# A graph network's neighbour layer: the high one-hot and its weighted copies with the column innermost

### What does this kernel compute?

```python
def _L1_gnn_ref(feat, edge_src, edge_dst, edge_weight, W_neigh, W_self, b_self):
    msg = feat[edge_src] * edge_weight[:, None]
    neigh_sum = jax.ops.segment_sum(msg, edge_dst, num_segments=n)
    deg = jax.ops.segment_sum(jnp.ones_like(edge_weight), edge_dst, num_segments=n)
    h_neigh = neigh_sum / jnp.maximum(deg, 1.0)[:, None]
    h_neigh = h_neigh @ W_neigh.T
    return feat @ W_self.T + b_self + h_neigh
...
x = _layernorm(x + _L1_gnn_ref(x, src, dst, edge_weight, L1_gnn_W_neigh, L1_gnn_W_self, L1_gnn_b_self), axis=-1)
```

### What was edited?

The high one-hot and its weighted copies lie as (tile j, column c) with c innermost, where they lay as (c, j). The constant it is compared with is expanded once to that layout, into rows of `offs`. The lists of the edges are read with the column contiguous and repeated over j. TensorE reads the moving operand of a column with a stride of eight elements. The low one-hot, which is the stationary operand, keeps its layout.

```diff
+        iota_high8 = offs[:, 0:4, :].rearrange("p a j -> p (a j)").bitcast(BF16).rearrange("p (j c) -> p j c", c=CB)
...
-            def high_hot(b, m, lists):
-                return tt(hot_high[:, b, 0, :].rearrange("p (c j) -> p c j", c=CB),
-                          iota_b[:, 0:NT].unsqueeze(1).broadcast_to([P, CB, NT]),
-                          wide(lists[:, 1, bass.ds(m, CB)], NT), ALU.is_equal)
+            def high_of(b, k):
+                return hot_high[:, b, k:k + 1, :].rearrange("p k (j c) -> p k j c", c=CB)
+
+            def listed(k, n_k, m):
+                return wlists[:, k:k + n_k, bass.ds(m, CB)].unsqueeze(2).broadcast_to([P, n_k, NT, CB])
+
+            link(v.tensor_copy(iota_high8[:, :, :], wide(iota_b[:, 0:NT], CB)), False)
...
-                        high_hot(b, m, wlists).then_inc(high_ready, 1)
+                        tt(high_of(b, 0), iota_high8[:, :, :].unsqueeze(1), listed(1, 1, m), ALU.is_equal).then_inc(high_ready, 1)
                         low_hot(b, m, wlists, CB - CA_WEIGHT)
                         v.wait_ge(high_ready, i * 2 + (b + q * (P // CB) + 1))
-                        tt(hot_high[:, b, 1:4, :].rearrange("p k (c j) -> p k c j", c=CB),
-                           hot_high[:, b, 0:1, :].rearrange("p k (c j) -> p k c j", c=CB).broadcast_to([P, 3, CB, NT]),
-                           wlists[:, 2:5, bass.ds(m, CB)].unsqueeze(3).broadcast_to([P, 3, CB, NT]),
-                           ALU.mult).then_inc(hot_ready, 1)
+                        tt(hot_high[:, b, 1:4, :].rearrange("p k (j c) -> p k j c", c=CB),
+                           high_of(b, 0).broadcast_to([P, 3, NT, CB]), listed(2, 3, m), ALU.mult).then_inc(hot_ready, 1)
...
                                 ins = mm(ps[:, 4 + 2 * g + h, at:at + NT], hot_low[sl, b, c * P:(c + 1) * P],
-                                         hot_high[sl, b, part, c * NT:(c + 1) * NT],
+                                         hot_high[sl, b, part, :].rearrange("p (j c) -> p c j", c=CB)[:, c, :],
                                          start=(n_p == 0), stop=(n_p == len(parts) - 1))
```

### What does the profiler show before the change?

The page is one execution under the profiler, slowest core; times in us unless marked ns, Lnnn a source line. Parts: engine busy times, 40 slices in busy tenths (PEclk is TensorE's granted clock), DMA queues, the critical chain, the costliest instruction groups (busy, mean ns, idle before and its releaser), DMA issues.

```text
span 3080.4 us, 61431 instructions
## 1 busy us (share of the span) xinstructions
PE 2458.4 (80%) x23968; PEld 1845.4 (60%) x23968; DVE 1377.0 (45%) x2743; ACT 654.1 (21%) x1485; POOL 820.3 (27%) x837
## 2 busy tenths in 40 slices
PE   6838889988688887999999999776676677777764
PEld 4636654445577777964554554466566666676663
DVE  8488864685798997960000010222222222222224
ACT  0124447200577775001111110100000000000000
POOL 0300000000000000000000000077777777777773
PEclk8555569997688898999999999756655655555565
DMA  3200000255000000110000000122221222221221
GB/s 89 43 28 0 0 14 1 87 180 94 3 4 4 4 4 7 55 30 1 1 1 1 1 1 1 30 58 57 57 57 56 57 57 58 57 59 56 58 57 44
DMA packets 98830, 113.20 MB, mean 37 GB/s; under 512 B 35812, under 2 KB 70153, under 8 KB 98395
## 3 DMA queue, kind: packets, MB, share of 16 engines
q0 software_dynamic: 27056, 56.28, 6.8%
q1 hardware_dynamic: 71598, 54.25, 6.5%
HBM read 104.84 MB, written 7.27 MB: 36 GB/s over the span
## 4 chain that ended last, share of the span: by engine, by line
PE 45%; POOL 23%; issue 15%; DVE 12%; DMA 2%; DVEq 1%; ACT 1%; POOLq 0%; SPq 0%; ACTq 0%
POOL quick_big L503 23%; PE quick_ps L1318 22%; PE quick_ps L1447 4%; PE quick_ps L1269 3%; DVE quick_hot_high L865 3%; PE quick_ps L1367 3%; PE quick_ps L1356 3%; PE quick_ps L1391 2%; PE quick_ps L1276 2%; PE quick_ps L1233 2%; DMA quick_big<-quick_low 1%; PE quick_ps L1271 1%; DVE quick_hot_high L708 1%; DVE quick_hot_high L692 1%; PE quick_ps L1274 1%
## 5 line engine op out<-in xcount | busy, mean ns | idle before, releaser
L503 POOL DMA_INDIRECT quick_big<-quick_table,quick_idx x808 | 796.3, 986 | 2088.6 <-DVE quick_idx L945 1842.7
L1485 PE MATMUL quick_ps<-quick_big 128*128 128x128 f32 x1616 | 401.7, 427 | 307.2 <-DVE quick_big L957 271.4
L1485 PEld LDWEIGHTS quick_ps<-quick_big 128*128 128x128 f32 x1616 | 344.1, 315 | 364.5 <-DVE quick_big L957 299.3
L1318 PE MATMUL quick_ps<-quick_A,quick_T 128*128 128x512 fp8e4 (+1 forms) x2625 | 540.5, 362 | 15.6 <-DVE quick_T L737 15.6
L1318 PEld LDWEIGHTS quick_ps<-quick_A,quick_T 128*128 128x128 bf16 x2625 | 226.5, 100 | 270.6 <-issue 42.1
L1491 PEld LDWEIGHTS quick_ps<-quick_big 128*128 128x128 f32 x1616 | 344.2, 322 | 0.0
L1491 PE MATMUL quick_ps<-quick_big 128*128 128x76 f32 x1616 | 343.2, 404 | 0.0
L953 DVE COPY quick_idx<-quick_src_e 128x8 int32 (+1 forms) x98 | 16.9, 173 | 589.6 <-DMA quick_big<-quick_table,quick_idx 589.6
L957 DVE TENSOR_TENSOR quick_big<-quick_big,quick_ps 128x512 f32<-128x512 f32 x202 | 138.9, 688 | 236.1 <-PE quick_ps L1485 217.8
L1186 ACT COPY quick_big<-quick_ps 128x128 f32<-128x128 f32 x101 | 26.8, 265 | 1017.9 <-PE quick_ps L1479 1017.9
L578 DVE TENSOR_TENSOR quick_big<-quick_const,quick_rel_e 128x608 f32<-128x608 f32 (+1 forms) x303 | 230.6, 787 | 1.9 <-PE quick_ps L1233 1.4
(11 more groups left out here) (196 smaller groups left out, 2416.8 us busy)
## 6 DMA issues: line engine op xcount, KB each, us to landing
quick_big<-quick_low SPq DMA_DIRECT2D x101, 256.0 KB, 3.8
quick_big<-quick_table,quick_idx POOLq DMA_INDIRECT x808, 2.5
quick_big<-in_edge_attr_dram SPq DMA_DIRECT2D x200, 64.0 KB, 1.7
quick_wlist<-quick_big SPq DMA_DIRECT2D x1, 2080.0 KB, 6.9
quick_T<-quick_wlist SPq DMA_DIRECT2D x1, 2080.0 KB, 16.2
quick_table<-quick_T SPq DMA_DIRECT2D x6, 256.0 KB, 2.2
out_dram<-quick_X SPq DMA_DIRECT2D x1, 1536.0 KB
quick_big<-in_dst_dram SPq DMA_DIRECT2D x2, 402.5 KB
```

Of the source, the lines that this page charges most:

```text
L503: pool.indirect_dma_start(out=out_of(r, t), out_offset=None, in_=table[:, :], in_offset=bass.IndirectOffsetOnAxis(ap=idx[:, r, t:t + 1], a ...
L1318: ins = mm(p_bank(k)[:, 0:wide_n], parts[:, j, part, :], A8[:, j, c * P:c * P + wide_n], start=(j == 0 and part == 0), stop=(j == NT - 1 a ...
L1485: ins = mm(ps[:, 7, t * P:(t + 1) * P], ea_t[:, r, :], EWB[:, 4 * h + t, :], start=True, stop=True)
```

### How long did it take before?

| what | us |
|---|---|
| median of three runs | 3073.54 |
| the profiled execution's own time | 3082.72 |
| its span in the profile | 3080.4 |
| stage of the pair batches, from 205 to 425 us: VectorE / ScalarE / TensorE busy | 187.99 / 99.11 / 184.85 |
| stage of the weighted adjacency, from 796 to 1217 us: VectorE / ScalarE / TensorE busy | 384.18 / 314.44 / 335.76 |
| longest single wait of TensorE's matmuls in that stage for the weighted copies (L865) | 8.3 |

### What was expected?

VectorE was taken to bound the adjacency stage, ScalarE and TensorE close behind; 0.25 us on some 75 groups (19 us) plus about 0.8 us at twelve pair ends, about 30 us together, gave 3044 us, range 3012 to 3072 us.

### Faster or slower?

The kernel now needs 1.0% more time.

The kernel became slower: 3108.51 us (median of four runs, 3094.16 to 3117.03) against 3074.09 us before (four runs too), a ratio of 1.0104 with a 95% interval of 1.0059 to 1.0149. The loss is about 1%, and clear of the noise. The forecast was 3044 us.

What follows compares the result with a forecast made beforehand.

Steps and rivals of the forecast that it cites:

- Who sets the pace before: Edge-weighted adjacency stage, 796 to 1217 us: VectorE sets the pace, 3.70 us a group before, near 3.45 us after.
- What VectorE saves: Adjacency stage: high one-hot and weighted copies take some 255 and 465 ns, 0.42 us less a batch, 83 us over the stage.
- How much of that reaches the end: Adjacency stage: 19 us from some 75 full-clock groups plus about 0.8 us at each of twelve pair ends, together about 30 us.
- The price of the strided reading: TensorE's small matmuls in the adjacency stage: moving operand read 16 bytes apart, as in the pair stage, which doesn't price it.
- the strongest way to the other side: Adjacency stage: 96 small matmuls at 24 instead of 15 ns, TensorE 4.2 us a group, kernel near 3115 us; slower 0.18.
- the two row halves overlap: Ground for doubting the reading's cost in the adjacency stage: at half clock 48 small matmuls still take 0.83 us.
- 0.18 for slower: Whole kernel: the chance given to a slower result, beside 0.71 for faster and 0.11 for the same.

### Why was the prediction wrong?

**The main cause.** TensorE pays for reading a moving operand whose columns lie 16 bytes apart: about 2.0 ns a column in each half of the partitions, which made the 96 small matmuls of a group (two batches of eight columns) 2.45 us where they took 1.38 to 1.47 us. With that reading alone put into the kernel before, the stage of the weighted adjacency grew from 420.4 to 482.4 us and the kernel from 3067.07 to 3125.54 us. With the new layout alone, and contiguous reading, the stage fell to 386.7 us and the kernel to 3029.57 us. Both together give 449.3 us for the stage and 3108.51 us.

**Who sets the pace before: right.** The prediction took VectorE for the engine that sets the pace of the stage, 3.70 us a group, and forecast 3.45 us after the change. When VectorE's operations were shortened and TensorE read as before, the groups followed at 3.46 us.

**What VectorE saves: right.** From the rates of the old layout and of an earlier stage that already had the column innermost, the prediction took 255 ns for the high one-hot and 465 ns for its three weighted copies. They take 261 and 464 ns, against 358 and 774 ns. The Trainium skill says of VectorE's 2x mode for 16-bit data that it wants a unit step in the innermost dimension (Advanced Engine Details and Errata, section VectorE Performance Modes). The trace agrees: with eight contiguous columns innermost and a repeated dimension around them, 600 elements take 464 ns, where they took 774 ns with a repeated value innermost.

**How much of that reaches the end: right.** VectorE became about 80 us shorter in the stage (the sum of the two operations: 358 + 774 - 261 - 464 = 407 ns for each of 200 batches), and the prediction let only about 30 us through, since ScalarE and TensorE stand close behind. The layout alone gave 33.7 us in the stage, and there VectorE waited 79.5 us for matmuls to give its buffers back.

**The price of the strided reading: the step that failed.** The prediction named this price as the strongest way to the other side (24 ns instead of 15 ns for each small matmul, 4.2 us a group and 3115 us), but set it aside and put it at nothing in its sum, "because the two row halves overlap". Measured were 25.5 ns a matmul (2.45 us / 96), 4.14 us a group where TensorE ran without a gap, and 3108.51 us. The halves do overlap: with the matmuls of one half left out, 48 took 2.44 us, as long as 96 of both. But an overlap of two hides a strided matmul only up to twice the 15 ns at which the contiguous ones follow (1.47 us / 96), an estimate of some 31 ns, and one takes 51 ns. The argument showed that there was room, not that the price fits into it. A second look at the earlier stage, whose matmuls read their moving operand 16 bytes apart already, would have shown that the price was open. A row of the kernel before, from the timeline of that stage:

```profile
207.73 1.83 PE L1367 MATMUL quick_ps<-quick_hot_high,quick_hot_low 128*128 128x50 bf16 x16 [0.49 <-DVE quick_hot_high L708]
```

These matmuls have 50 moving columns and follow at some 114 ns (1.83 us / 16), which allows up to 2.3 ns a column; 2.0 ns was measured in the changed stage. The prediction said that this stage doesn't price the reading, and then took the price as likely small; 0.18 for slower was too little.

**Why 16 bytes and not the stride as such.** With the columns 4 bytes apart the 96 matmuls took 1.39 us, with 8 bytes 1.41 us, with 16 bytes 2.45 us. The Trainium skill says that SBUF has lines of 16 bytes and that at least two accesses must fall into a line to hide the latency of the memory (Advanced Engine Details and Errata, section Memory Cachelines). The three strides agree with that: 8 bytes leave two columns in a line and cost no pace, 16 bytes leave one. The rule says that such a reading costs, not how much. By themselves the runs show that the cost sets in somewhere above 8 bytes and is there at 16; that lines are the reason they don't show.

**What it is not.** TensorE's granted clock doesn't explain it: the 96 strided matmuls of a group take 2.45 us where the clock is about 0.50 and where it is 1.00. Nor does a faster VectorE disturb TensorE: with VectorE at its new rate and contiguous reading the median matmul takes 171 ns, as before.

### What carries over to other kernels?

A layout is chosen for its writer and its reader together: here VectorE gained 407 ns a batch, and TensorE, which stood next in line, lost some 490 ns a batch (2.45 less 1.47 us, for two). When a reader's access becomes strided, look for a measured row of the same operand at the same stride and divide its whole pace by its columns; if that is an upper bound far above what can be hidden, the price is open and the chances must say so. Reading with a stride of two or four elements, instead of eight, kept the matmuls' pace here; whether a layout with such short runs helps as much is open: that VectorE keeps its rate when only two or four columns lie next to each other wasn't tried.

### What was not expected of the hardware?

- A moving operand with 16 bytes between columns is read at about 2.0 ns a column (51 ns for a matmul of 25), and the granted clock doesn't change it: 96 matmuls take 2.45 us at a clock of about 0.50 and at 1.00. Strides of 4 and 8 bytes cost no pace (1.39 and 1.41 us for 96).
- Matmuls on the two halves of the partitions overlap fully even where the reading limits them: 96 on both halves take 2.45 us, 48 on one half 2.44 us.
- With the second half's matmuls left out, the kernel got slower, 3153.04 us in one run against 3108.51 us with both. The granted clock from 824 to 1170 us was 0.64 on average, where from 824 to 1244 us it was 0.89 with both halves; TensorE was busy for 97% of the one stretch and 96% of the other. Why the clock was lower wasn't tested.
